# Bias matmuls over all 128 rows with a selector tile in an attention, routing and expert kernel

### Which function is being tuned?

```python
xn  = layernorm(x)                                   # x: 2 x 4096 x 512
qkv = einsum('bsm,mhd->bshd', xn, Wqkv) + bqkv       # 16 heads of 96 = q, k, v of 32
# the attention's einsum works over the heads of one token (16 x 16 scores per token, causal)
w   = softmax(mask(q @ k.T / sqrt(32)))
s   = einsum('bshd,hdm->bsm', w @ v, Wout) + bout
logits = xn @ w_gate                                 # 8 experts, the best 2, softmax over the two
h   = silu(xn_sorted @ wi_0[e]) * (xn_sorted @ wi_1[e])
g   = silu(sum over the two experts of weight * (h @ wo[e]))
out = x + s * g
```

### What was edited?

The operand `ones_r` (all ones) is replaced by selector tiles. A selector is 1 in the two rows of its bias and 0 in the other 126; the matmul now takes all 128 rows of the selector and of `biases`. For that, `biases` is zeroed first, so that rows which hold no bias count as zero or are selected away. The selectors of key and query are made in `prepare`, that of the output in `combine` (with an iota and a fill on GpSimd and three operations on VectorE). A buffer, `scale`, is laid into another one (`sumsT`).

```diff
 def add_bias(bank, sb, tensor, n):
-    rows = slice(GROUP * n, GROUP * n + 2)
-    tensor.matmul(bank[:], sb["ones_r"][rows], sb["biases"][rows], start=True, stop=False)
+    tensor.matmul(bank[:], sb["bias_rows"][n][:], sb["biases"][:], start=True, stop=False)
@@ prepare
-        ZEROED = 7
+        ZEROED = 8
+                g.memset(r32(sb["biases"][:]), 0.0).then_inc(consts, 1)
                 dve.wait_ge(consts, ZEROED)
-                st.did(v.tensor_copy(sb["ones_r"][:], onesf[:]))
                 dve.wait_ge(rows_ready, 2)
+                st.did(v.tensor_scalar(pairno[:], rowno[:, 0:1], 1, None, ALU.arith_shift_right)); st.wait()
+                for n in range(2):
+                    st.did(v.tensor_scalar(pairf[:, n:n + 1], pairno[:], float(GROUP // 2 * n), None, ALU.is_equal))
+                st.wait()
+                for n in range(2):
+                    st.did(v.tensor_scalar(sb["bias_rows"][n][:], onesf[:], pairf[:, n:n + 1], None, ALU.mult))
@@ attend_and_route
-        total, scale = t("total", [P, ROUTE_TILES, BLOCKS], F32), t("scale", [P, ROUTE_TILES, BLOCKS], F32)
+        total = t("total", [P, ROUTE_TILES, BLOCKS], F32)
+        scale = sumsT[:, :, 0, :]
-                    st.did(v.reciprocal(scale[:], total[:])); st.wait()
-                    st.did(v.tensor_tensor(total[:], total[:], scale[:], ALU.mult)); st.wait()
+                    st.did(v.reciprocal(scale, total[:])); st.wait()
+                    st.did(v.tensor_tensor(total[:], total[:], scale, ALU.mult)); st.wait()
@@ combine, GpSimd
+                g.iota(rowno[:], pattern=[[0, 1]], base=0, channel_multiplier=1).then_inc(rows_ready, 1)
+                g.memset(onesf[:], 1.0).then_inc(rows_ready, 1)
@@ combine, VectorE
+                dve.wait_ge(rows_ready, 2)
+                v.tensor_scalar(rowno[:], rowno[:], 1, None, ALU.arith_shift_right).then_inc(rows_ready, 1)
+                dve.wait_ge(rows_ready, 3)
+                v.tensor_scalar(rowf[:], rowno[:], float(GROUP), None, ALU.is_equal).then_inc(rows_ready, 1)
+                dve.wait_ge(rows_ready, 4)
+                v.tensor_scalar(bias_rows[:], onesf[:], rowf[:], None, ALU.mult).then_inc(bias_rows_ready, 1)
@@ combine, TensorE
+                pe.wait_ge(bias_rows_ready, 1)
-                        add_bias(out, sb, m, 2)
+                        m.matmul(out[:], bias_rows[:], sb["biases"][:], start=True, stop=False)
```

More of the change, by code:

```diff
@@ L157, in prepare @@
         rowno, rowf = t("rowno", [P, 2], I32), t("rowf", [P, 3], F32)
+        pairno, pairf = t("pairno", [P, 1], I32), t("pairf", [P, 2], F32)
         second = t("second", [P, BLOCKS, 2], F32)
@@ L1021, in combine @@
         turn_rows = t("turn_rows", [P, P], F32)
+        rowno, rowf, bias_rows = t("c_rowno", [P, 1], I32), t("c_rowf", [P, 1], F32), t("bias_rows_out", [P, P], F32R)
+        rows_ready, bias_rows_ready, onesf = sem("c_rows_ready"), sem("bias_rows_ready"), t("c_onesf", [P, P], F32)
         weight_sum = t("weight_sum_ordered", [P, TILES, HEADS], F32)
@@ L1238, in build @@
             "weight_sum": t("weight_sum", [P, TILES, HEADS], F32), "value_sum": t("value_sum", [P, TILES, DH], F32),
-            "ones_r": t("ones_r", [P, P], F32R),
+            "bias_rows": [t(f"bias_rows{n}", [P, P], F32R) for n in range(2)],
             "ident": t("ident", [P, P], F32), "ident_bf": t("ident_bf", [P, P], BF16),
```

### What does the profiler show before the change?

How to read it: one execution, slowest core, us unless ns; L and a number is a source line. 1 busy time by engine, 2 the same in 40 slices (tenths; PEclk the granted TensorE clock), 3 DMA queues, 4 the chain that set the end, 5 groups by cost and what they waited for, 6 DMA issues and landing times. The chain is left out here.

```text
span 1787.2 us, 32027 instructions
## 1 busy us (share of the span) xinstructions
PE 1453.6 (81%) x9221; PEld 887.5 (50%) x9285; DVE 1056.0 (59%) x2000; ACT 667.7 (37%) x1141; POOL 545.0 (30%) x568
## 2 busy tenths in 40 slices
PE   0998494948668695950599999999999998999998
PEld 0444252524334352530366666666666664777666
DVE  5675483938456575865244444444444444899999
ACT  1443252524233342530244444444444443444443
POOL 2103131221313131314121212121212211888886
PEclk9999696988789796985799999999999999999999
DMA  2324132232313242410244343434344343688886
GB/s 99 100 66 66 36 84 34 73 50 70 60 47 65 53 76 36 92 20 0 80 115 112 112 116 107 117 106 117 108 115 109 114 114 104 219 259 256 259 260 228
DMA packets 115022, 190.05 MB, mean 106 GB/s; under 512 B 35280, under 2 KB 43472, under 8 KB 114992
## 3 DMA queue, kind: packets, MB, share of 16 engines
q1 hardware_dynamic: 79152, 107.80, 21.0%
q0 software_dynamic: 25216, 69.30, 15.0%
q10 hardware_dynamic: 10624, 12.58, 3.0%
HBM read 120.08 MB, written 69.53 MB: 106 GB/s over the span
## 5 line engine op out<-in xcount | busy, mean ns | idle before, releaser
L861 POOL DMA_INDIRECT xg<-xn_rows_scratch,rows x136 | 128.5, 945 | 525.5 <-PE psum L966 471.2
L498 ACT ACTIVATE k_diag<-k_turned,qk_inv 32x512 f32<-32x512 f32 x256 | 184.0, 719 | 236.7 <-DVE k_turned L631 234.3
L751 PE MATMUL psum<-ident,xs 128*128 128x128 f32 x256 | 48.3, 320 | 224.2 <-DVE xs L613 224.2
L949 PE MATMUL psum<-wi_hi,xgT_hi 128*128 x544 | 206.9, 380 | 0.3 <-DVE xgT_lo L912 0.3
L950 PE MATMUL psum<-wi_lo,xgT_hi 128*128 x544 | 206.8, 380 | 0.0
L951 PE MATMUL psum<-wi_hi,xgT_lo 128*128 x544 | 206.7, 380 | 0.0
L923 DVE SCALAR_TENSOR_TENSOR gated<-th,psum 128x256 f32<-128x256 f32 x136 | 57.3, 422 | 227.5 <-ACT th L894 227.5
L460 POOL TENSOR_TENSOR rstd<-rstd,minus_half 128x1 f32<-128x1 f32 x64 | 35.8, 560 | 479.9 <-DVE rstd L603 412.2
L912 DVE TENSOR_TENSOR xgT_lo<-psum,xgT_hi 128x512 f16<-128x512 f32 x136 | 94.1, 692 | 125.1 <-ACT xgT_hi L877 125.1
L877 ACT ACTIVATE xgT_hi<-psum 128x512 f16<-128x512 f32 x136 | 81.2, 597 | 183.4 <-PE psum L966 183.4
L751 PEld LDWEIGHTS psum<-ident,xs 128*128 128x128 f32 x256 | 31.6, 160 | 225.7 <-DVE xs L613 134.5
(11 more groups left out here) (214 smaller groups left out, 3449.3 us busy)
## 6 DMA issues: line engine op xcount, KB each, us to landing
expert_rows_scratch<-e_out SPq DMA_DIRECT2D x136, 256.0 KB, 3.2
xs<-in_x_rows SPq DMA_DIRECT2D x64, 256.0 KB, 3.1
xn_rows_scratch<-xs SPq DMA_DIRECT2D x64, 256.0 KB, 2.0
xr<-in_x_rows SPq DMA_DIRECT2D x64, 256.0 KB, 4.2
out<-final SPq DMA_DIRECT2D x64, 256.0 KB, 2.5
raw<-in_wi ACTq DMA_DIRECT2D x16, 512.0 KB
raw<-in_wo ACTq DMA_DIRECT2D x8, 512.0 KB, 3.5
rows<-lists_scratch SPq DMA_DIRECT2D x136, 0.5 KB, 2.0
```

The source lines that it names most:

```text
L498: last = a.activation(k_diag[s % 2][part, :, group, :], k_turned[part, :].rearrange("p (b c) -> p b c", c=GROUP), ACT.Copy, scale=sb["qk_i ...
L861: pool.indirect_dma_start(xg[s][:], None, dram["xn_rows"], IndirectOffsetOnAxis(rows[s][:, 0:1], 0)).then_inc(gathered[s], 16)
L949: m.matmul(banks[2 + o][:], xT_hi[o][:, k, :], weights("wi_hi", e, k), start=k == 0, stop=False)
```

### What were the times without the change?

| | before |
|---|---|
| time, median of 3 runs | 1787.06 us (1783.92 to 1794.67) |
| span of the profiled execution (no time of its own is given beside it) | 1787.2 us |
| TensorE matmul busy | 1453.6 us (81%) |
| TensorE weight load busy | 887.5 us (50%) |
| VectorE busy | 1056.0 us (59%) |
| ScalarE busy | 667.7 us (37%) |
| GpSimd busy | 545.0 us (30%) |
| mean granted TensorE clock | 0.919 |

### What was expected?

The prediction took VectorE to set the pace in routing and, as it assumed, in combine, with TensorE keeping up. It summed 1787 - 5 (routing) - 2 (combine) + 1 (added work) = 1781 us, range 1766 to 1790 us.

### Did it help?

Faster: a run takes 0.86% less time than it did.

| | before | after |
|---|---|---|
| time, median of 11 runs | 1786.38 us (1780.05 to 1802.26) | 1768.6 us (1763.11 to 1782.66) |
| ratio to before | | 0.9914, 95% interval 0.9884 to 0.9943 |
| span of the profiled execution | 1787.2 us | 1765.7 us |
| routing, first turn of a tile to the last scores | 753.1 us | 730.9 us |
| experts, first to last product | 638.5 us | 639.9 us |

The kernel became 17.8 us faster, three times the 5 to 6 us that were forecast, and the time lies near the lower end of the range. The stage rows are differences of starts and ends read from the two traces, whose spans differ by 21.5 us, a little more than the medians: routing lost 22.2 us, the experts' part grew by 1.4 us and combine lost 1.1 us.

The account below looks back on a forecast made before the run.

Parts of the forecast that it names:

- The cost of one bias: Both stages: a 128-row bias matmul streams like others, saving some 0.25 us per bias, 32 us in routing, 16 us in combine.
- VectorE sets the tile's pace with its own work and TensorE merely keeps up: Routing stage: little of TensorE's saving lies on the path; only VectorE's waits for a projection go, 5 us over 64 tiles.
- which a faster TensorE doesn't shorten: Routing stage: VectorE's long wait for the expert weights' transfer, 50.4 us in three turns, was to stay.
- The combine stage and the added work: Combine: VectorE taken as the limit, 2 us gained; tiny VectorE operations and two GpSimd fills ahead of the loops cost about 1 us.
- The slower one: Late combine selector and unhidden 128-row load add 0.1 us per tile and a few us of start: 1795 us; no own chance.
- The faster one: Both loops: TensorE sets the pace, half of 48 us arrives, 1763 us; faster by over 1% was given 0.22.

### Why the gain was forecast too small

**The main cause.** The key and query bias matmuls, two per tile of the routing stage, stood across TensorE's stream, and TensorE was what set the pace of most undisturbed tiles. (Eight tiles make a turn; two tiles of each later turn hold a stall, in which VectorE waits for the expert weights' transfer and for GpSimd, and the other tiles are called undisturbed.) With them put back on two rows, and everything else of the change kept, the kernel took 1790.18 us, against 1790.01 us for the kernel before on the same chip (ratio 1.0007, 0.9979 to 1.0034); with them on 128 rows the ratio is 0.9914. The step from tile to tile went from 8.24 to 7.88 us, at a granted clock of 1.00 in both. Between the two profiled executions routing became 22.2 us shorter, where the forecast had 5 us.

**The cost of one bias: right in kind, mis-sized by place.** The forecast took 0.25 us saved per bias for all three. By the medians of the starts at full clock (granted 1.00, 2.4 GHz), the query's pair of steps (product before to bias to product after) fell from 737 to 452 ns, 285 ns saved; the key's from 632 to 545 ns, 87 ns saved; the output's two steps behind the bias fell from 749 to 545 ns, 204 ns saved. So a routing tile saves 0.37 us, not 0.5, and 64 tiles 24 us, not 32. The key's bias stands behind the score matmuls, which load 32 columns at a time, before and after the change; there the 128 rows saved less. The query's stands between products that use all 128 rows and columns. With the query bias alone on two rows the tile took 8.16 us.

The weight loads show the difference. Before, timeline with loads (PEld), around a query bias:
```profile
439.69 0.38 PE L725 MATMUL psum<-wk_hi,xT_lo 128*128 128x512 f16 x1
...
440.00 0.18 PEld L126 LDWEIGHTS psum<-biases,ones_r 2*128 2x128 f32 x1 [0.42 <-issue]
440.00 0.50 PE L126 MATMUL psum<-biases,ones_r 2*128 2x512 f32 x1
```
After:
```profile
425.71 0.38 PE L731 MATMUL psum<-wk_hi,xT_lo 128*128 128x512 f16 x1
425.71 0.19 PEld L125 LDWEIGHTS psum<-biases,bias_rows 128*128 128x128 f32 x1
425.74 0.59 PE L125 MATMUL psum<-biases,bias_rows 128*128 128x512 f32 x1
```
The two-row load starts 0.31 us behind the product before it, the 128-row load with it; so it is in all 64 tiles of either kernel (medians 307 and 2 ns). The idle 0.42 us before the two-row load is put down to issue: the profile shows nothing that it waited for. The load itself is hardly shorter on two rows: medians 182 and 190 ns.

The Trainium skill, page "TensorEngine Tiling (Array Packing)", section "Tiling Modes", says that a change of tiling mode drains TensorE. If a matmul on two rows is such a change, the 737 ns from the product before the query's bias to the one behind it agree with that: two ordinary steps of 215 ns would take 430 ns, and with 128 rows they take 452 ns. The small gain of the key's bias agrees too, since it follows the score matmuls' 32 columns in either kernel. A drain as such is no row of the trace, and no run tells it from a load that starts late for another reason, so this is a likely reason and not a shown one. The Trainium skill's page "TensorE: Matmul & The Clock Gate", section "LDWEIGHTS (loading the stationary operand)", says that the rows don't matter for a load's duration; 182 against 190 ns agrees.

**The step that failed: "VectorE sets the tile's pace with its own work and TensorE merely keeps up".** It rested on VectorE having waited only 1.7 us for a projection in 270 us of routing, scaled to 5 us. Two things were wrong with it. That stretch was no sample: the whole stage holds 14.7 us of this wait in 14 places. And a short wait on one side doesn't say that the other has slack: the side that was not read had TensorE waiting for nobody outside the stalls, and undisturbed tiles that took 8.24 or 8.25 us each (8.65 us for the one in each turn where the rank matmuls join), which is what a stage paced by one engine's own stream looks like. VectorE was nearly as dense: in four such tiles TensorE was busy for 32.80 of 33.38 us and VectorE for 29.83 us. What was right in the step is the bound behind it: without any key and query bias the ratio to the kernel before was 0.9933 (on another chip), no better than the 0.9914 with 128 rows, and a tile of 7.29 us by TensorE's own stream then took 9.65 us where TensorE waited 1.78 and 0.35 us for VectorE. Of the 18 us that 49 undisturbed steps could give at 0.37 us each, 10.5 us arrived (411.3 to 400.8 us). After the change TensorE waits 12 times between 60 and 780 us for VectorE's transpose of the key bank, where before it did so not once, and in each later turn one step that had been 8.24 us became 8.64 us: there VectorE takes back what the tiles before it had won.

**The wait "which a faster TensorE doesn't shorten".** VectorE's wait for the expert weights' transfer was to stay. It went from 109.0 to 94.3 us, and was 111.6 us with the routing biases back on two rows and 96.5 us with only the output bias there. Most of that is one turn: from the end of the transfer's issue to VectorE's first use it took 31.0 and 26.5 us with two rows, 19.2 and 18.1 us with 128. Part of it moved elsewhere: with VectorE's waits for GpSimd (94.3 and 26.4 us before, 82.2 and 33.0 us after) and for the next tile's rows (1.5 and 9.7 us) the sum went from 231.2 to 219.2 us. The tiles around the stalls show the same 12 us, the other half of what the profiled executions differ by: 323.6 and 326.2 us with two rows, 311.8 and 318.5 us with 128 in the routing. Two runs of a kind differ by up to 7 us there. On another chip these tiles took 303.6 us with the query bias on two rows and 308.2 us without the biases, in the opposite order. With the transfer cut to a quarter the gain was 16 us still (1725.22 to 1709.08 us, four runs each, whose ranges overlap). So the gain doesn't need the long wait, but how the earlier work shortens the stalls, and whether it does so on every chip, stays open.

**The combine stage and the added work: right.** 2 us were allowed for the combine stage; with the output bias alone back on two rows its loop took 268.6 us against 266.9 us, although TensorE's part fell by 0.2 us per tile with 128 rows: VectorE, busy for 255.5 of 260 us in this stage with either form, is the limit there. About 1 us of added start-up was forecast: routing started 0.6 us later, combine 1.0 us.

**The alternatives named.** The slower one, a weight load that doesn't hide and a late selector, did not come about. The faster one, TensorE setting the pace so that half of the saving, 24 us, arrives, is what happened, with 17.8 us; but its sum is right in part by luck, since half of 48 us counted the combine stage, which gave next to nothing, and left out the stall tiles, which gave half. That 1768.6 us lies inside the range of 1766 to 1790 us is owed to the room left for this alternative, and not to the path on which 1781 us was added up.

### What carries over to other kernels?

A small matmul that uses few rows can cost more than its columns when it stands among full-array ones, as the two-row query bias here did with 285 ns: look at the distances from the start before to the start behind it, not at its record. Before you call an engine off the path, read the waits of both sides over the whole stage, and the step from tile to tile: equal steps without a wait on an engine point to this engine as the one that sets them, even where another is nearly as busy. And when two engines are that close, expect the second to take over soon: here only 10.5 of the 18 us that TensorE saved in the undisturbed tiles arrived, and dropping the bias matmuls altogether gave nothing more.

### What did the runs show of the hardware?

A weight load of 128 columns in fp32r took about as long for 2 rows as for 128 (182 and 190 ns). In a stream of full-array products the 2-row one was not loaded ahead of its turn (it started 307 ns behind the product before it), and the 128-row one was (2 ns). Taking in 126 more rows, in which the selector is zero, made the query's bias matmul cheaper in its stream by 285 ns (737 to 452 ns), and the key's, behind score matmuls of 32 columns, by 87 ns (632 to 545 ns).
